# Group norm statistics of eight images moved ahead of the image loop in a two-layer Trainium2 kernel

## The chip, the cores and the metric

The kernel runs on one core of one Trainium2 chip. The metric is the device time of one launch in microseconds (us); the number to predict is the median of the runs of the changed kernel. Lower is better.

## The reference, cut to what matters

The input `x` is 8 images of 8 channels of 256x256 floats. Two residual layers follow each other. The first normalises each image in four groups of two channels and sends it through a Fourier neural operator; the second normalises again and runs a state space scan.

```python
def _gn(v, G=4, eps=1e-5):
    B_, C_, H_, W_ = v.shape
    g = v.reshape(B_, G, C_ // G, H_, W_)
    m = jnp.mean(g, axis=(2, 3, 4), keepdims=True)
    s = jnp.var(g, axis=(2, 3, 4), keepdims=True)
    return ((g - m) / jnp.sqrt(s + eps)).reshape(v.shape)

x = x + _L0_conv_ref(_gn(x), ...)   # fc0, 4 spectral layers, fc1, fc2
x = x + _L1_conv_ref(_gn(x), ...)   # pixel unshuffle, layer norm, scan, shuffle
```

The mean and variance of the first `_gn` depend on `x` alone, so they can be made at any time before the image is used. In `_L0_conv_ref` a linear step (fc0) widens each group, four layers add a low-mode spectral convolution to a 1x1 one, and fc1 (128 hidden units a group), an activation and fc2 end it.

## The kernel before

`fno_stage` (L44) is the first layer and `mamba_stage` the second; a block boundary divides them, so all engines finish the first before the second begins. The change is in `fno_stage` alone. Each engine has a program of its own, with a loop `Fori(0, NB)` over the eight images, and semaphores between them. There is no planner: the order of the work is what is written out.

The setup ahead of the loop clears buffers, loads constants, derives scales on VectorE, fills the lower half of `h` with a constant (L620, one long copy), and splits the weights of fc1 into three pieces (L626 to L637). The last step raises `setup_v` to 9, for which SyncE (L228) and ScalarE wait.

For each image SyncE first loads it dense, as 128 partitions of 4096 floats, into `xc[0]`, which is a part of `scratch` (L231). VectorE takes eight `bn_stats` and a `bn_aggr` (L642, L646), TensorE averages over the partitions of a group with `gblk_s` twice (L365, L367), ScalarE takes a root (L511), and VectorE leaves two numbers a partition in `gnm` (L659, L661). As soon as the `bn_aggr` is done with `xc[0]` (`st_part`), SyncE loads the image again in eight chunks, in another layout, eight transfers for each of input and grid rows taken together (L238, L240). Two buffers of `scratch` alternate: chunk `c` waits until TensorE has read chunk `c - 2` (`fc0_mm`). VectorE normalises a chunk (L668), TensorE multiplies it (L382), ScalarE copies the product into `h` (L516). Four spectral layers follow (SyncE loads `wmix` for each), and then the tail: `h` is split into bf16 pieces (L733 to L739), SyncE copies them into `stack` (again a part of `scratch`, L266), TensorE does fc1 (L403) and fc2 (L418) with ScalarE between them (L530), VectorE adds the residual into `xr` (L748, the last part of `scratch`), and GpSimd loads (L565) and stores (L575) `xr`.

What sets the order at the end of an image is this wait of SyncE, after which its loop comes round to the dense load:

```python
sp.wait_ge(x1_out, (b + 1) * (NRC * G * 16))
stand(sp)
```

`x1_out` counts the landed stores of the result. `z_mm` counts the fc1 products, after the last of which nobody reads `stack`.

Of the kernel before, what the change touches and what calls it, by code (L numbers as in the profile page):

```python
# [43 lines left out]
def fno_stage(nc, ctx_nb, x, x1, grid, ident, gblk, gnsel, dfty, dftx, invy, invx,  # L44
# [4 lines left out]
    with ctx:  # L49
# [3 lines left out]
        def sem(name):  # L53
            return ctx.enter_context(nc.semaphore(name))
# [36 lines left out]
        mv = sb("mv", [128, 2])  # L91
        dev = sb("dev", [128, 2])
        gn = sb("gn", [128, 4])
        gnm = sb("gnm", [128, 2])
        PS = ctx.enter_context(nc.psum_tensor("PSF", [128, 8, BLOCK], F32))

        PART = YBLK * CH
# [48 lines left out]
        const_in = sem("const_in")  # L146
        setup_v = sem("setup_v")
        setup_a = sem("setup_a")
        dense_in = sem("dense_in")
        st_part = sem("st_part")  # L150
        st_sum = sem("st_sum")
        st_v = sem("st_v")
        st_sqrt = sem("st_sqrt")
        xc_in = [sem("xc_in0"), sem("xc_in1")]
        xc_norm = sem("xc_norm")
        fc0_mm = sem("fc0_mm")
# [62 lines left out]
        @block.sync  # L219
        def _(sp):  # L220
            for t, src in CONSTS:
                sp.dma_start(full(t), src).then_inc(const_in, 16)

            sp.wait_ge(setup_v, 1)

            sp.dma_start(w1_raw, w1f).then_inc(w1_raw_in, 16)

            sp.wait_ge(setup_v, 9)  # L228

            with sp.Fori(0, NB) as b:  # L230
                sp.dma_start(xc[0], x_dense[b]).then_inc(dense_in, 16)  # L231

                sp.wait_ge(st_part, 2 * b + 1)
                for c in range(NCHUNK):
                    if c >= 2:
                        sp.wait_ge(fc0_mm, b * NPAIR + (c - 1) * 4)
                    for g in range(G):
                        sp.dma_start(xc[c % 2][QUAD * g:QUAD * g + 4, :],  # L238
                                     x_half[b, 4 * g:4 * g + 4, c * CHUNK:(c + 1) * CHUNK]).then_inc(xc_in[c % 2], 16)
                        sp.dma_start(xc[c % 2][QUAD * g + 4:QUAD * g + 8, :],  # L240
                                     grid[:, c * CHUNK:(c + 1) * CHUNK]).then_inc(xc_in[c % 2], 16)
                with sp.Fori(0, NLAYER) as l:
                    n = b * NLAYER + l

                    sp.wait_ge(o_ready, START + 2 * n)
                    stand(sp)
                    sp.wait_ge(z_used, ZBUF + b * (PIX // BLOCK * G))
                    sp.dma_start(wflat, wsp[l]).then_inc(wmix_in, 16)

                sp.wait_ge(o_ready, START + 2 * (b + 1) * NLAYER)  # L250
                sp.dma_start(w2_s.rearrange("p g m -> p (g m)"), w2f).then_inc(w12_in, 16)

                sp.wait_ge(h_written, START + (b + 1) * HPB)

                first_stack(sp, b, ORDER[0])
                first_stack(sp, b, ORDER[2])

                def move(u, piece):

                    held = pieces_h[piece] if piece < 2 else piece_last(u)  # L260
                    slots = [slot for slot, (hp, _) in enumerate(SLOTS) if hp == piece]

                    sp.wait_ge(piece_ready, b * (NUNIT * 4) + (4 * u + [1, 3, 4][piece]))
                    for slot in slots:
                        for g in range(G):
                            sp.dma_start(stack[u % 2][SROW * slot:SROW * (slot + 1), g, :],  # L266
                                         held[SROW * g:SROW * (g + 1), :]).then_inc(stack_in[g], 16)

                for u in range(1, NUNIT):
                    if u >= 2:  # L270
                        sp.wait_ge(z_mm, b * (PIX // BLOCK * G) + (u - 1) * (UNIT // BLOCK * G))
                        stand(sp)
                    for piece in range(3):
                        move(u, piece)

                sp.wait_ge(x1_out, (b + 1) * (NRC * G * 16))
                stand(sp)
            sp.wait_ge(x1_out, NB * NRC * G * 16)

        def pe_layer(pe, n, hbase):  # L280
# [75 lines left out]
        def _(pe):  # L356
            pe.sem_inc(z_used, ZBUF)
            pe.wait_ge(const_in, 16 * len(CONSTS))
            pe.wait_ge(setup_v, 2)
            with pe.Fori(0, NB) as b:  # L360

                pe.wait_ge(x1_done, AHEAD + b * (PIX // BLOCK))

                pe.wait_ge(st_part, 2 * b + 1)
                nc.tensor.matmul(bank(0)[:, 0:1], gblk_s[:, :], mv[:, 0:1], start=True, stop=True).then_inc(st_sum, 1)  # L365
                pe.wait_ge(st_part, 2 * b + 2)
                nc.tensor.matmul(bank(0)[:, 1:2], gblk_s[:, :], dev[:, 1:2], start=True, stop=True).then_inc(st_sum, 1)  # L367

                pe.wait_ge(st_sqrt, b + 1)
                stand(pe)  # L370
                with pe.Fori(0, NCHUNK // 2) as cc:
                    for c in range(2):
                        pe.wait_ge(xc_norm, b * NCHUNK + cc * 2 + (c + 1))
# [123 lines left out]
        def _(act):  # L497
# [6 lines left out]
            act.wait_ge(setup_a, 1)  # L504
            nc.scalar.activation(spt[:, 12:24], spt[:, 12:24], ACT.Ln, bias=1.0).then_inc(setup_a, 1)

            act.wait_ge(setup_v, 9)
            with act.Fori(0, NB) as b:

                act.wait_ge(st_v, (b + 1) * 3)  # L510
                nc.scalar.activation(gn[:, 2:3], gn[:, 1:2], ACT.Sqrt).then_inc(st_sqrt, 1)  # L511
                with act.Fori(0, NPAIR // 8) as kk:
                    for k in range(8):
                        act.wait_ge(fc0_mm, b * NPAIR + kk * 8 + (k + 1))
# [18 lines left out]
        @block.gpsimd  # L533
        def _(pool):
            with pool.Fori(0, NB) as b:
                with pool.Fori(0, NLAYER) as l:
                    n = b * NLAYER + l

# [17 lines left out]
                stand(pool)  # L556

                def load(c):
                    if c >= 2:
                        pool.wait_ge(x1_out, b * (NRC * G * 16) + (c - 1) * G * 16)  # L560
                        stand(pool)
                    for q in range(2):
                        for yh in range(2):
                            lo = QUAD * (2 * q + yh)
                            pool.dma_start(xr[c % 2][lo:lo + 4, :],  # L565
                                           x_half[b, 8 * q + yh:8 * q + 8:2,
                                                  c * RCHUNK:(c + 1) * RCHUNK]).then_inc(xr_in[c % 2], 16)
# [18 lines left out]
        def _(v):  # L586
# [30 lines left out]
            for l in range(1, NLAYER):  # L617
                v.tensor_scalar(wl_s[:, l, :], wl_s[:, l, :], inv_r[:, l:l + 1], None, ALU.mult)

            v.tensor_copy(h[64:128, :].rearrange("p (y x) -> p y x", x=H),  # L620
                          invx_s[64:128, None, :].to_broadcast([64, HALF, H]))
            v.memset(stats[:, :, :], 0.0)

            v.wait_ge(w1_raw_in, 16)
            w1_flat = w1_s.rearrange("p g m -> p (g m)")
# [11 lines left out]
            v.tensor_copy(w1_flat, w1_acc).then_inc(setup_v, 1)  # L637
            v.wait_ge(setup_v, 9)
            with v.Fori(0, NB) as b:
                v.wait_ge(dense_in, (b + 1) * 16)  # L640
                for j in range(8):
                    m = v.bn_stats(stats[:, j, :], xc[0][:, j * 512:(j + 1) * 512])  # L642
                m.then_inc(st_v, 1)
                v.wait_ge(st_v, b * 3 + 1)
                stand(v)
                v.bn_aggr(mv[:, :], stats[:, :, :].rearrange("p a b -> p (a b)")).then_inc(st_part, 1)  # L646
                v.wait_ge(st_part, 2 * b + 1)
                v.wait_ge(st_sum, 2 * b + 1)
                v.tensor_copy(gn[:, 0:1], bank(0)[:, 0:1])
                v.tensor_tensor(dev[:, 0:1], mv[:, 0:1], bank(0)[:, 0:1], ALU.subtract).then_inc(st_v, 1)  # L650
                v.wait_ge(st_v, b * 3 + 2)
                v.scalar_tensor_tensor(dev[:, 1:2], dev[:, 0:1], dev[:, 0:1], mv[:, 1:2],
                                       ALU.mult, ALU.add).then_inc(st_part, 1)
                v.wait_ge(st_sum, 2 * b + 2)
                v.tensor_scalar(gn[:, 1:2], bank(0)[:, 1:2], 1e-5, None, ALU.add).then_inc(st_v, 1)
                v.wait_ge(st_sqrt, b + 1)
                v.reciprocal(gn[:, 3:4], gn[:, 2:3])

                v.tensor_scalar(gnm[:, 0:1], gn[:, 0:1], gnsel_s[:, 0:1], None, ALU.mult).then_inc(mixv, 1)  # L659
                v.wait_ge(mixv, (b * (2 + 12 * NLAYER)) + 1)  # L660
                v.tensor_scalar(gnm[:, 1:2], gn[:, 3:4], gnsel_s[:, 0:1], gnsel_s[:, 1:2],  # L661
                                ALU.mult, ALU.add).then_inc(mixv, 1)
                v.wait_ge(mixv, (b * (2 + 12 * NLAYER)) + 2)
                stand(v)
                with v.Fori(0, NCHUNK // 2) as cc:
                    for c in range(2):
                        v.wait_ge(xc_in[c], (b * (NCHUNK // 2) + cc + 1) * (2 * G * 16))
                        v.tensor_scalar(xc[c], xc[c], gnm[:, 0:1], gnm[:, 1:2], ALU.subtract,  # L668
                                        ALU.mult).then_inc(xc_norm, 1)
                with v.Fori(0, NLAYER) as l:  # L670
                    n = b * NLAYER + l
# [3 lines left out]
                    v.transpose(G_flat, F1).then_inc(g_ready, 1)  # L675

                    v.wait_ge(f_copied, n + 1)
                    mv0 = b * (2 + 12 * NLAYER) + 2 + l * 12
                    v.wait_ge(wmix_in, (n + 1) * 16)

                    def product(slot, w_part, f_part, lo, hi):
# [1117 lines left out]
```

## Time and profile before

| What | us |
|---|---|
| median of 3 runs | 22172.48 |
| lowest and highest | 22171.16, 22175.89 |
| the profiled execution | 22183.45 |
| its span, first to last instruction | 22181.9 |
| TensorE busy | 15082.6 (68%) |
| VectorE busy | 15451.9 (70%) |
| ScalarE busy | 12729.9 (57%) |
| GpSimd busy | 14619.7 (66%) |

The span is what the profile sees; the execution's time holds 1.55 us more around it. The first layer ends near 8.17 ms of the span, the second fills the rest. In the profile PE is TensorE's matmul, PEld its weight load, DVE VectorE, ACT ScalarE, POOL GpSimd and SP SyncE; a "q" behind the name is the engine's sequencer. A row of the trace gives start and duration in us, engine, line, operation, what it writes and reads with its shape, the count, and in brackets how long the engine sat idle before and what ended that.

### The profile page before, as it was taken

To read this page: it belongs to the slowest core of one execution; us is meant where nothing else is said; L and a number is where in the kernel's file an instruction comes from. 1 tells how busy PE (TensorE), PEld (TensorE's weight loads), DVE (VectorE), ACT (ScalarE), POOL (GpSimd) and SP (SyncE) were. 2 spreads that over 40 slices of the span, in tenths; PEclk is the share of its full clock that TensorE was granted. 3 is DMA by queue.
4 is the path that set the end of the run, shared out by engine and by line. 5 is a ranking of instruction groups with operands and counts; after the bars stand their busy time and mean duration, and the time that the engine had idled before them with its cause. 6 is when DMAs were issued, how large, how long until landed. Compare 5 with 4: busy or idle time off the path is not lost.

```text
span 22181.9 us, 309219 instructions
## 1 busy us (share of the span) xinstructions
PE 15082.6 (68%) x79038; PEld 5555.7 (25%) x79038; DVE 15451.9 (70%) x13830; ACT 12729.9 (57%) x17547; POOL 14619.7 (66%) x7856
## 2 busy tenths in 40 slices
PE   7787877777777856666666666666666666666666
PEld 5261625344352611111111111111111111111111
DVE  3323333333323238999999999999999999999999
ACT  4656555565646555555555555555555555555555
POOL 0202121121202028999999999999999999999999
PEclk9898988888888976767777776777767677676777
DMA  0303121221203034545555455454545555454554
GB/s 24 72 18 75 27 62 38 50 51 38 63 24 73 19 95 154 164 163 161 164 161 165 161 164 164 161 164 162 164 160 165 163 161 164 161 165 163 162 163 155
DMA packets 838848, 2651.29 MB, mean 120 GB/s; under 512 B 172440, under 2 KB 208544, under 8 KB 828832
## 3 DMA queue, kind: packets, MB, share of 16 engines
q1 hardware_dynamic: 768608, 2591.33, 37.4%
q0 software_dynamic: 65536, 33.78, 0.8%
q14 instruction: 1412, 11.57, 0.2%
q10 hardware_dynamic: 2880, 7.87, 0.2%
q8 instruction: 412, 6.75, 0.1%
HBM read 2296.23 MB, written 50.59 MB: 106 GB/s over the span
## 4 chain that ended last, share of the span: by engine, by line
DVE 23%; issue 21%; POOL 10%; ACT 5%; DVEq 2%; PE 1%; POOLq 0%; ACTq 0%; DMA 0%; SPq 0%
DVE hs L1618 16%; POOL hc L1567 7%; DVE drive L1607 6%; POOL drive L1576 3%; ACT PSM L1364 2%; ACT L1364 1%; POOL dtx L1586 1%; DVEq L1617 1%; PE PSM L1215 1%; PE PSM L1198 0%; ACT L1472 0%; DVEq L1615 0%; DVE ta L1641 0%; ACT L1443 0%; ACT wm L1475 0%
## 5 line engine op out<-in xcount | busy, mean ns | idle before, releaser
L1618 DVE TENSOR_TENSOR_SCAN hs<-PSM,carry,drive 128x512 f32<-128x512 f32 x8208 | 9940.2, 1270 | 582.8 <-ACT PSM L1364 382.3
L1567 POOL TENSOR_TENSOR hc<-hs,cb 128x1024 f32<-128x1024 f32 x4104 | 9582.3, 2365 | 607.8 <-DVE hs L1618 583.9
L1198 PE MATMUL PSM<-hc,ident_m 64*64 64x512 f32 x32808 | 6432.4, 870 | 4724.5 <-POOL hc L1567 4723.2
L1364 ACT ACTIVATE PSM<-dt_,a_neg 128x512 f32<-128x512 f32 x8208 | 5575.7, 688 | 4217.6 <-DVE hs L1618 4107.5
L1576 POOL TENSOR_TENSOR drive<-dtx,bb 128x1024 f32<-128x1024 f32 x1539 | 3640.4, 2365 | 0.0
L1198 PEld LDWEIGHTS PSM<-hc,ident_m 64*64 64x64 f32 x32808 | 1224.0, 171 | 9485.8 <-issue 9478.2
L1607 DVE TENSOR_TENSOR drive<-PSM,bb 128x1024 f32<-128x1024 f32 x2565 | 3090.1, 1207 | 465.1 <-ACT PSM L1376 253.6
L540 POOL COPY scratch<-wcur 96x2560 f32<-96x2560 f32 (+1 forms) x96 | 289.4, 3033 | 3809.6 <-ACT wcur L465 2989.9
L530 ACT ACTIVATE Gs<-PSF,b1sp,sp_f 128x1024 f32<-128x1024 f32 x1536 | 1786.4, 1203 | 1064.3 <-PE PSF L403 1035.9
L403 PE MATMUL PSF<-scratch,w_s 120*128 120x512 bf16 x4096 | 1381.1, 431 | 944.5 <-DMA scratch<-h 670.8
L350 PE MATMUL PSF<-h,scratch 128*80 128x256 f32 x8192 | 1814.6, 385 | 83.4 <-DVE scratch L711 83.4
L350 PEld LDWEIGHTS PSF<-h,scratch 128*80 128x80 f32 x8192 | 1755.1, 215 | 146.2 <-DVE scratch L711 98.8
L453 DVE COPY scratch<-PSF 128x640 f32<-128x640 f32 x512 | 422.3, 825 | 1919.8 <-PE PSF L290 1919.8
L748 DVE SCALAR_TENSOR_TENSOR scratch<-PSF,b_s,scratch 128x512 f32<-128x512 f32 x512 | 384.0, 750 | 1938.0 <-PE PSF L418 1857.7
L565 POOL DMA_DIRECT2D scratch<-in_x_dram x1024 | 533.7, 521 | 1532.5 <-DMA x_dram<-scratch 827.1
L575 POOL DMA_DIRECT2D x_dram<-scratch x1024 | 593.0, 585 | 1409.8 <-DVE scratch L748 1282.0
L418 PE MATMUL PSF<-Gs,wmix 128*32 128x512 f32 x6144 | 1200.8, 650 | 5.3 <-ACT z_last L530 5.3
L493 ACT ACTIVATE h<-PSF,spb,sp_r 80x1024 f32<-80x1024 f32 x768 | 923.0, 1203 | 376.6 <-PE PSF L350 374.6
L403 PEld LDWEIGHTS PSF<-scratch,w_s 120*128 120x128 bf16 x4096 | 262.2, 102 | 2455.1 <-issue 1096.0
L1370 ACT COPY carry<-hs 128x4 f32<-128x4 f32 x2051 | 402.4, 196 | 791.5 <-DVE hs L1618 783.6
L382 PE MATMUL PSF<-scratch,w_s 128*80 128x512 f32 x1024 | 513.3, 665 | 296.2 <-DVE scratch L668 296.2
L290 PE MATMUL PSF<-ident_s,h 80*128 80x80 f32 x8192 | 642.8, 236 | 43.5 <-ACT h L493 33.4
(181 smaller groups left out, 13306.2 us busy)
## 6 DMA issues: line engine op xcount, KB each, us to landing
bb<-bc_dram SPq DMA_DIRECT2D x2052, 512.0 KB, 5.0
cb<-bc_dram SPq DMA_DIRECT2D x2052, 512.0 KB, 4.1
scratch<-wmix SPq DMA_DIRECT2D x2480, 80.0 KB
wmix<-in_wsp_dram SPq DMA_DIRECT2D x32, 1200.0 KB, 6.8
scratch<-h SPq DMA_DIRECT2D x480, 80.0 KB
shuf<-x_dram SPq DMA_DIRECT2D x528, 32.0 KB
u<-shuf SPq DMA_DIRECT2D x260, 64.0 KB, 2.7
bc_dram<-bcs SPq DMA_DIRECT2D x65, 256.0 KB, 4.2
```

Of the source, the lines that this page charges most:

```text
L290: m = nc.tensor.transpose(bank(PAIR[t % 3] + xh)[:, CH * i:CH * (i + 1)], h[0:CH, x0:x0 + HALF], ident_s[0:CH, 0:CH])
L350: m = nc.tensor.matmul(PS[0:CH, PAIR[k % 3] + (yy // 2) % 2, (yy % 2) * H:(yy % 2 + 1) * H], rowW[:, yy, :], h[:, H * yy:H * (yy + 1)], st ...
L403: m = nc.tensor.matmul(bank([0, 4][i % 2] + yh), w1_s[0:STACK, 2 * g + yh, :], stack[i // (STEPS // 2)][0:STACK, g, blk * BLOCK:(blk + 1) ...
L418: m = nc.tensor.matmul(PS[lo:lo + QUAD, 6 + blk % 2, :], w2_s[:, 2 * ORDER[s % G] + yh, :], z[s % ZBUF][:, yh * BLOCK:(yh + 1) * BLOCK], s ...
L493: nc.scalar.activation(out, bank(PAIR[k % 3], 2)[0:CH, :], ACT.Silu, scale=sp_r[0:CH, bass.ds(l, 1)], bias=spb[0:CH, bass.ds(l, 1)]).then_ ...
L530: nc.scalar.activation(z[i % ZBUF], bank([0, 4][i % 2], 2), ACT.Silu, scale=sp_f[:, g:g + 1], bias=b1sp[:, g:g + 1]).then_inc(z_act, 1)
L1198: m = nc.tensor.matmul(PS[cols, YB + a, :], ident_m[rows, rows], hc[rows, q % 4, dh, :], start=False, stop=False, skip_group_check=True, t ...
L1364: nc.scalar.activation(decay(q, dh), dt_[:, dh, :], ACT.Exp, scale=a_neg[:, q % PAIRS, 2 * (q // PAIRS) + dh:2 * (q // PAIRS) + dh + 1]).t ...
L1567: nc.gpsimd.tensor_tensor(hc[:, q % 4, :, :], hs[:, q % 4, :, :], row_of(cb, q), ALU.mult).then_inc(hc_done, 1)
L1576: nc.gpsimd.tensor_tensor(drive[:, q % 4, :, :], dtx[:, :, :], row_of(bb, q), ALU.mult).then_inc(px_done, 1)
L1607: v.tensor_tensor(drive[:, q % 4, :, :], dtx_p, row_of(bb, q), ALU.mult).then_inc(bx_done, 1)
L1618: v.tensor_tensor_scan(hs[:, q % 4, dh, :], decay(q, dh), drive[:, q % 4, dh, :], carry[:, q, dh:dh + 1], ALU.mult, ALU.add).then_inc(scan ...
```

## The change

The statistics of all images are made in the setup, each from its own dense load into `h` (eight slices of 4096 columns), which is not in use yet. They stand ahead of the long copy into the lower half of `h`. `gnm` gets a slot for each image, and the normalising instruction takes its scalars from `gnm[:, b]` by the loop's register. SyncE's chunk loads of an image wait for `z_mm` of the image before, in the place of `x1_out`; the wait for `x1_out` stands between the chunk loads and the layers, and GpSimd gets one at the head of an image.

```diff
-        gnm = sb("gnm", [128, 2])
+        gnm = sb("gnm", [128, NB, 2])
...
-        dense_in = sem("dense_in")
+        dense_in = [sem(f"dense_in{b}") for b in range(NB)]
+        gn_step = sem("gn_step")
...
             sp.dma_start(w1_raw, w1f).then_inc(w1_raw_in, 16)
+            for b in range(NB):
+                sp.dma_start(h[:, b * CHUNK:(b + 1) * CHUNK], x_dense[b]).then_inc(dense_in[b], 16)
             sp.wait_ge(setup_v, 9)
             with sp.Fori(0, NB) as b:
-                sp.dma_start(xc[0], x_dense[b]).then_inc(dense_in, 16)
-                sp.wait_ge(st_part, 2 * b + 1)
+                sp.wait_ge(z_mm, b * (PIX // BLOCK * G))
+                stand(sp)
                 for c in range(NCHUNK):
...
+                sp.wait_ge(x1_out, b * (NRC * G * 16))
+                stand(sp)
                 with sp.Fori(0, NLAYER) as l:
...
-                sp.wait_ge(x1_out, (b + 1) * (NRC * G * 16))
-                stand(sp)
             sp.wait_ge(x1_out, NB * NRC * G * 16)
...
 # TensorE: the two products of each image, in a plain loop ahead of its Fori
+            for b in range(NB):
                 pe.wait_ge(st_part, 2 * b + 1)
                 nc.tensor.matmul(bank(0)[:, 0:1], gblk_s[:, :], mv[:, 0:1], ...).then_inc(st_sum, 1)
                 pe.wait_ge(st_part, 2 * b + 2)
                 nc.tensor.matmul(bank(0)[:, 1:2], gblk_s[:, :], dev[:, 1:2], ...).then_inc(st_sum, 1)
...
 # ScalarE: the eight roots, ahead of its wait for setup_v and its Fori
+            for b in range(NB):
+                act.wait_ge(st_v, (b + 1) * 3)
+                nc.scalar.activation(gn[:, 2:3], gn[:, 1:2], ACT.Sqrt).then_inc(st_sqrt, 1)
...
 # GpSimd
             with pool.Fori(0, NB) as b:
+                pool.wait_ge(x1_out, b * (NRC * G * 16))
+                stand(pool)
...
 # VectorE, ahead of the copy into h[64:128]
+            for b in range(NB):
+                v.wait_ge(dense_in[b], 16)
+                for j in range(8):
+                    m = v.bn_stats(stats[:, j, :], h[:, b * CHUNK + j * 512:b * CHUNK + (j + 1) * 512])
...              # the chain that stood in the Fori, unchanged, its last two steps on gn_step
+                v.tensor_scalar(gnm[:, b, 1:2], gn[:, 3:4], gnsel_s[:, 0:1], gnsel_s[:, 1:2],
+                                ALU.mult, ALU.add).then_inc(gn_step, 1)
+            v.wait_ge(gn_step, 2 * NB)
             v.tensor_copy(h[64:128, :].rearrange("p (y x) -> p y x", x=H),
                           invx_s[64:128, None, :].to_broadcast([64, HALF, H]))
-            v.memset(stats[:, :, :], 0.0)
...
-                        v.tensor_scalar(xc[c], xc[c], gnm[:, 0:1], gnm[:, 1:2], ALU.subtract,
+                        v.tensor_scalar(xc[c], xc[c], stat(0), stat(1), ALU.subtract,
                                         ALU.mult).then_inc(xc_norm, 1)
```

## Rows read from the trace of the kernel before

**Rows 1.** The page: span, busy time of each engine.

```profile
span 22181.9 us, 309219 instructions
PE 15082.6 (68%) x79038; PEld 5555.7 (25%) x79038; DVE 15451.9 (70%) x13830; ACT 12729.9 (57%) x17547; POOL 14619.7 (66%) x7856
```

**Rows 2.** Waits of SyncE, 0 to 8200 us: us in total, times, longest.

```profile
SPq L204 <- DMA x_dram<-scratch: 229.7, 8, 29.6
SPq L238 <- DVE mv L646: 103.0, 8, 13.0
```

**Rows 3.** Timeline of TensorE at the end of the first image.

```profile
1047.05 0.60 PE L403 MATMUL PSF<-scratch,w_s 120*128 120x512 bf16 x2 [0.20 <-ACT Gs L530]
...
1049.71 0.60 PE L418 MATMUL PSF<-z_last,wmix 128*32 128x512 f32 x2
```

**Rows 4.** Timeline of SyncE's issues, same place.

```profile
1059.42 0.36 SPq L231 DMA_DIRECT2D scratch<-in_x_dram  x1
1072.96 0.29 SPq L238 DMA_DIRECT2D scratch<-in_x_dram  x1
```

**Rows 5.** Timeline of VectorE, same place.

```profile
1050.40 0.75 DVE L748 SCALAR_TENSOR_TENSOR scratch<-PSF,b_s,scratch 128x512 f32<-128x512 f32 x1 [3.25 <-PE PSF L418]
1067.57 4.84 DVE L642 BATCH_NORM_STATS2 stats<-scratch 128x6 f32<-128x512 f32 x8 [16.42 <-DMA scratch<-in_x_dram]
...
1085.16 2.41 DVE L668 TENSOR_SCALAR scratch<-scratch,gnm 128x4096 f32<-128x4096 f32 x1 [9.30 <-DMA scratch<-in_grid_dram]
1091.72 2.41 DVE L668 TENSOR_SCALAR scratch<-scratch,gnm 128x4096 f32<-128x4096 f32 x1 [4.16 <-DMA scratch<-in_grid_dram]
```

**Rows 6.** Timeline of TensorE at the end of the seventh image.

```profile
7143.63 0.60 PE L403 MATMUL PSF<-scratch,w_s 120*128 120x512 bf16 x2 [0.20 <-ACT Gs L530]
```

**Rows 7.** Timeline of SyncE's issues, same place.

```profile
7169.15 0.29 SPq L238 DMA_DIRECT2D scratch<-in_x_dram  x1
```

**Rows 8.** Timeline of the setup and of the first image's head, all engines.

```profile
12.01 0.33 SPq L226 DMA_DIRECT2D scratch<-in_w1f_dram  x1
...
18.54 17.22 DVE L620 COPY h<-Gs 64x32768 f32<-64x32768 f32 x1
...
44.94 0.69 DVE L637 CAST w_s<-scratch 128x1024 bf16<-128x1024 f32 x1
...
45.90 0.36 SPq L231 DMA_DIRECT2D scratch<-in_x_dram  x1
53.95 4.84 DVE L642 BATCH_NORM_STATS2 stats<-scratch 128x6 f32<-128x512 f32 x8 [8.31 <-DMA scratch<-in_x_dram]
...
59.34 0.34 SPq L238 DMA_DIRECT2D scratch<-in_x_dram  x1
...
62.17 0.27 DVE L661 TENSOR_SCALAR gnm<-gn,gnsel_s 128x1 f32<-128x1 f32 x1 [0.25 <-DVE gnm L659]
```

**Rows 9.** DMA issues, 0 to 8200 us: count, size, median us to landing.

```profile
scratch<-in_x_dram SPq DMA_DIRECT2D x8, 2048.0 KB, 8.0
scratch<-in_w1f_dram SPq DMA_DIRECT2D x1, 512.0 KB, 3.2
```

**Rows 10.** Busy by stretch: length, each engine's busy us, PEclk, DMA share, GB/s.

```profile
47.90:52.90 5.00, 0.00 (x0) 0.00 (x0) 0.00 (x0) 0.00 (x0) 0.00 (x0) 1.00 0.89 370
59.40:71.00 11.60, 1.14 (x4) 0.96 (x4) 1.15 (x7) 0.20 (x1) 0.00 (x0) 1.00 0.25 60
```

**Rows 11.** DMA queues, 1047.8 to 1059.4 us: packets, MB, share of 16 engines.

```profile
q0 software_dynamic: 226, 0.12, 6.4%
```

**Rows 12.** Line L733, 700 to 1060 us: duration ns min/median/max of its sequencer.

```profile
L733 DVEq FUSED_REGOPS  x12: 57/57/57, 725.2 to 1007.4; - x12
```

**Rows 13.** Timeline of VectorE in the second layer, one row a chunk.

```profile
11401.83 0.67 DVE L1647 TENSOR_TENSOR fin<-xres,PSM 128x512 f32<-128x512 f32 x1
...
11616.84 0.68 DVE L1647 TENSOR_TENSOR fin<-xres,PSM 128x512 f32<-128x512 f32 x1
...
11828.97 0.67 DVE L1647 TENSOR_TENSOR fin<-xres,PSM 128x512 f32<-128x512 f32 x1
```

More of the change, by code:

```diff
@@ L359, in _ @@
             pe.wait_ge(setup_v, 2)
-            with pe.Fori(0, NB) as b:
-                pe.wait_ge(x1_done, AHEAD + b * (PIX // BLOCK))
+            for b in range(NB):
                 pe.wait_ge(st_part, 2 * b + 1)
@@ L367, in _ @@
                 nc.tensor.matmul(bank(0)[:, 1:2], gblk_s[:, :], dev[:, 1:2], start=True, stop=True).then_inc(st_sum, 1)
-                pe.wait_ge(st_sqrt, b + 1)
+            with pe.Fori(0, NB) as b:
+                pe.wait_ge(x1_done, AHEAD + b * (PIX // BLOCK))
                 stand(pe)
@@ L505, in _ @@
             nc.scalar.activation(spt[:, 12:24], spt[:, 12:24], ACT.Ln, bias=1.0).then_inc(setup_a, 1)
+            for b in range(NB):
+                act.wait_ge(st_v, (b + 1) * 3)
+                nc.scalar.activation(gn[:, 2:3], gn[:, 1:2], ACT.Sqrt).then_inc(st_sqrt, 1)
             act.wait_ge(setup_v, 9)
             with act.Fori(0, NB) as b:
-                act.wait_ge(st_v, (b + 1) * 3)
-                nc.scalar.activation(gn[:, 2:3], gn[:, 1:2], ACT.Sqrt).then_inc(st_sqrt, 1)
                 with act.Fori(0, NPAIR // 8) as kk:
@@ L558, in load @@
                 def load(c):
-                    if c >= 2:
-                        pool.wait_ge(x1_out, b * (NRC * G * 16) + (c - 1) * G * 16)
-                        stand(pool)
+                    pool.wait_ge(x1_out, b * (NRC * G * 16) + max(c - 1, 0) * G * 16)
+                    stand(pool)
                     for q in range(2):
@@ L618, in _ @@
                 v.tensor_scalar(wl_s[:, l, :], wl_s[:, l, :], inv_r[:, l:l + 1], None, ALU.mult)
+            for b in range(NB):
+                v.wait_ge(dense_in[b], 16)
+                for j in range(8):
+                    m = v.bn_stats(stats[:, j, :], h[:, b * CHUNK + j * 512:b * CHUNK + (j + 1) * 512])
+                m.then_inc(st_v, 1)
+                v.wait_ge(st_v, b * 3 + 1)
+                v.bn_aggr(mv[:, :], stats[:, :, :].rearrange("p a b -> p (a b)")).then_inc(st_part, 1)
+                v.wait_ge(st_part, 2 * b + 1)
+                v.wait_ge(st_sum, 2 * b + 1)
+                v.tensor_copy(gn[:, 0:1], bank(0)[:, 0:1])
+                v.tensor_tensor(dev[:, 0:1], mv[:, 0:1], bank(0)[:, 0:1], ALU.subtract).then_inc(st_v, 1)
+                v.wait_ge(st_v, b * 3 + 2)
+                v.scalar_tensor_tensor(dev[:, 1:2], dev[:, 0:1], dev[:, 0:1], mv[:, 1:2],
+                                       ALU.mult, ALU.add).then_inc(st_part, 1)
+                v.wait_ge(st_sum, 2 * b + 2)
+                v.tensor_scalar(gn[:, 1:2], bank(0)[:, 1:2], 1e-5, None, ALU.add).then_inc(st_v, 1)
+                v.wait_ge(st_sqrt, b + 1)
+                v.reciprocal(gn[:, 3:4], gn[:, 2:3])
+                v.tensor_scalar(gnm[:, b, 0:1], gn[:, 0:1], gnsel_s[:, 0:1], None, ALU.mult).then_inc(gn_step, 1)
+                v.wait_ge(gn_step, 2 * b + 1)
+                v.tensor_scalar(gnm[:, b, 1:2], gn[:, 3:4], gnsel_s[:, 0:1], gnsel_s[:, 1:2],
+                                ALU.mult, ALU.add).then_inc(gn_step, 1)
+            v.wait_ge(gn_step, 2 * NB)
             v.tensor_copy(h[64:128, :].rearrange("p (y x) -> p y x", x=H),
                           invx_s[64:128, None, :].to_broadcast([64, HALF, H]))
-            v.memset(stats[:, :, :], 0.0)
             v.wait_ge(w1_raw_in, 16)
@@ L639, in _, with stat @@
             with v.Fori(0, NB) as b:
[L640 to L664, printed above, removed]
+                def stat(i):
+                    return gnm[:, bass.ds(b, 1), i:i + 1].rearrange("p a s -> p (a s)")
                 with v.Fori(0, NCHUNK // 2) as cc:
@@ L677, in _ @@
                     v.wait_ge(f_copied, n + 1)
-                    mv0 = b * (2 + 12 * NLAYER) + 2 + l * 12
+                    mv0 = b * (12 * NLAYER) + l * 12
                     v.wait_ge(wmix_in, (n + 1) * 16)
```

## The prediction

> **What bounds the kernel now.** I read the page first. Over the whole span no engine is full: VectorE is busy for 15451.9 of 22181.9 us, TensorE for 15082.6 [rows 1]. That is a mean over two layers of different kinds, and the diff touches only the first, so the share of the span says nothing of its worth. I went on to the waits of SyncE, because the change moves what SyncE waits for. Two of them matter: it waits eight times, 103.0 us in all, for the `bn_aggr` of L646 before it may load the chunks, and eight times, up to 29.6 us, for landed stores of the result [rows 2]. Then I read the end of the first image engine by engine. The last fc1 product starts at 1047.05 and takes 0.60, so TensorE has done with `stack` at 1047.65, and its last fc2 ends at 1050.31 [rows 3]. VectorE's last residual ends at 1051.15. After that nothing computes until the dense load lands: SyncE issues it at 1059.42, when the stores have landed [rows 4], VectorE starts the statistics at 1067.57, the first chunk load is issued at 1072.96, and the first chunk is normalised at 1085.16 [rows 4, 5]. So from 1051.15 to 1085.16 the kernel hangs on one string: store landing, dense load, statistics, chunk load. This stretch is latency; no busy share shows it, and it is there between each two images, seven times.
>
> **What the change takes out of the loop.** The chunk loads of the next image now wait for the last fc1 product. Before, they came 1072.96 - 1047.65 = 25.31 us after it at the first image's end, and 7169.15 - 7144.23 = 24.92 us at the seventh's [rows 3, 4, 6, 7]; over all seven the mean is 25.06 (24.54 to 25.55), 175.4 us in sum. SyncE has issued all its piece copies by then and stands at that wait, so it reacts at once: from the end of the last setup step, 44.94 + 0.69 = 45.63, to the issue that waited for it, 45.90, is 0.27 us [rows 8], 7 x 0.27 = 1.9 us in all. What is late next? The first chunk was normalised 12.2 us after its first issue [rows 4, 5]; from 1047.9 that makes 1060.1, which is 9 us behind the last residual (1051.15). TensorE and VectorE are therefore free before the chunk lands, the load stays the thing waited for, and the 25 us go in full. The displaced wait for `x1_out`, now ahead of the layers, comes after the whole of fc0 (eight chunks of about 12 us), long after 1059.42, and costs nothing; if that cover were gone it would cost the 12 us from 1047.65 to 1059.42. Behind it on SyncE are only the `wmix` loads. GpSimd's new wait at the head of the image stands before work that waits for the layers anyway. The products, root and statistics no longer part the tail from the head; ScalarE's table load for the root was made ahead of its wait and hidden, so its going counts nothing.
>
> **What the early loads may collide with.** They now fly beside the last stores. The software queue took 6.4% of 16 engines over 11.6 us in that stretch, 0.064 x 16 x 11.6 = 11.9 engine-us [rows 11]. The chunk loads keep about a quarter of the engines busy, four of sixteen (its second row) [rows 10]. If all store packets fell on those four, they would add 11.9 / 4 = 3.0 us to a landing; if none did, 0; spread over sixteen it is 0.7. I take 0.7, since the store rows show nothing of a few engines being full: 7 x 0.7 = 5.2 us, with 0 and 21 as the ends. The Trainium skill, page "DMA: Bandwidth & Descriptors", section "Issuing engines are not separate DMA queues", speaks against a free overlap: transfers of SyncE and GpSimd end up on the same sixteen DMA engines and interleave. By that rule the 5.2 us are owed, without it none, and the sum would be 5 us better.
>
> **The normalising instruction** now takes its scalars by a register. There are 64 of them; of each pair of chunks only the first is on the path (the second of a pair is normalised while TensorE still works at the first), so 32 count. The nearest row is the register work ahead of L733, 57 ns [rows 12]. Two such would be 0.1 us, 32 x 0.1 = 3.2 us. The ends are 0, if they run before the wait, and 0.3 each, 9.6 us.
>
> **What it adds to the setup.** VectorE ended its small steps at 18.54 before the long copy. Now it first waits for image 0. A dense load alone takes 8.0 us, the fc1 weights ahead of it 3.2 for a quarter of the bytes [rows 9]. The middle of a dense load runs at 370 GB/s or more (its first row) [rows 10], so the 0.5 MB ahead of it add about 1.2 us: 12.4 + 8.0 + 1.2 = 21.6 for the first statistics (18.54 is no bound then; with nothing ahead it would be 20.4). One image's chain, from `bn_stats` at 53.95 to the last `gnm` step's end at 62.44, is 8.49 us [rows 8]; the next image's `bn_stats` follows its last step closely, and I take 8.4. The next loads come in order behind the first, at 2.1 MB / 370 GB/s = 5.7 us each, and even at 8.0 each they would stay ahead of 8.4, so VectorE's chain sets the pace: 21.6 + 8 x 8.4 = 88.8. Then come the copy and the splitting of the weights as before, 45.63 - 18.54 = 27.1 us [rows 8]: 115.9. With 0.27 for SyncE the first chunk load is issued at 116.1, against 59.34 before [rows 8], so +56.8 us. That loads of one queue land in order, and not all together at the end, is read from the chunks: 16 transfers are issued without a break, and the first eight are used 6.6 us before the second eight [rows 5]. Were they not in order, 16.8 MB at 370 GB/s would hold the first statistics until about 60, 38 us more; this is the upper end. Nothing hides the setup chain, as all engines wait for it.
>
> The same skill page, section "Measured (HBM→SBUF, 128 partitions, SWDGE, issued from GpSimd)", gives 79.0 us of DMA time for 16 MB, which would be 9.9 us an image, over the 8.4: an estimate by that page has the loads set the pace and the setup some 14 us longer, so the sum would stand at about -95. The rate in the trace (370 GB/s) makes it 45 us, and I go by the trace.
>
> **The sum:** -175.4 + 1.9 + 5.2 + 3.2 + 56.8 = -108.3 us. Against the profiled execution, 22183.45 us (span 22181.9 and 1.55 around it), that gives 22075.2. This execution stood 11.0 us over the median of the runs, 22172.48; the runs are what is compared, so I put the sum to the median: 22064.
>
> **The rivals.**
> - *The setup costs more, not the boundary less.* All eight dense loads land together: -108.3 + 38 = -70, 22102. Against it is the order of the chunks. Chance 0.08.
> - *The early chunk loads gain only from the dense load, because they are held up until the stores have landed* (1059.42). Then a boundary saves 1072.96 - 1059.42 = 13.5 us, 95 in all, and the sum is -95 + 60 = -35: 22138, within the bound of no change. For it: both are in `scratch` and on the same DMA engines. Against: stores take 6.4% of them. Chance 0.06.
> - *The other side: the second layer gets slower.* VectorE, TensorE, ScalarE and GpSimd all get a longer straight piece ahead of the loops, so that every later loop body lies elsewhere in the instruction stream. The second layer's chunks, 64 of them, follow each other at 215.0 us or, for some, 212.1 [rows 13]; so something of about 3 us can come and go in a chunk. If each chunk gained 3 us, that is +192, net +84: 22256. It decides from 108 / 64 = 1.7 us a chunk. Against it: the long and the short distance stand side by side in one body of code, so they are no sign of where it lies. Chance 0.04.
> - *The change does nothing* at the boundary, since the first chunk would still be waited for by something that comes at 1085: no row of any engine between 1051 and 1085 is outside the string. The setup alone would then cost 60: 22232. Chance 0.02.
>
> **How the numbers follow.** The forecast has 0.80. Its own ends: 20.4 for the first statistics, no collision and no register cost give -175.4 + 1.9 + 55.6 = -118, 22054; collision 21, registers 9.6 and the late dense loads give -175.4 + 1.9 + 21 + 9.6 + 56.8 + 38 = -48, 22124. The second layer's placement may add or take some 10 us. I give 22035 to 22115. A measurement tells this kernel from no change at 0.2%, 44 us: faster is below 22128, slower above 22217. Faster 0.88 (forecast, first rival), same 0.07, slower 0.05.
>
> **What would show each step.** In the profile after, SyncE's first chunk load of an image stands within 0.5 us of the last L403 of the one before, and the first normalising about 12.2 to 13 us behind it, at some 60 us from the tail's start in place of 85; the statistics run in steps of 8.4 us from about 21.6 with no DMA wait between them; the long copy starts near 89, the first chunk load near 116. The period of an image falls by about 24 us, and the second layer's length (first to last instruction behind the boundary) stays within 10 us. I am wrong if the chunk loads land more than 16 us after issue, if the statistics wait for DMA, or if the second layer's chunk period moves.

## The result, and the profile after

The changed kernel takes 21909.86 us (median of 4 runs, 21891.4 to 21922.96), the kernel before 22174.18 (4 runs). The ratio is 0.988, 95% interval 0.9868 to 0.9892: 264 us faster, where 108 were forecast and the range ended at 22035. The prediction was wrong in size.

The page of the changed kernel, span and busy time; beside [rows 1] no engine's busy time moved by more than 13 us:

```profile
span 21908.8 us, 309219 instructions
...
PE 15069.7 (69%) x79038; PEld 5548.6 (25%) x79038; DVE 15452.4 (71%) x13829; ACT 12735.9 (58%) x17572; POOL 14619.3 (67%) x7856
```

So of the 273.1 us by which the span fell nearly all are idle time. The first issue of the second layer (SyncE's first load of its constants) divides them. Line L1086 of the kernel before, and the same line, L1088, of the kernel after, each line's own instructions:

```profile
L1086 SPq DMA_DIRECT2D ident_m<-in_ident_dram x1: 362/362/362, 8179.6 to 8179.6; - x1
```

```profile
L1088 SPq DMA_DIRECT2D ident_m<-in_ident_dram x1: 363/363/363, 8059.9 to 8059.9; - x1
```

The first layer lost 119.7 us, near the 108.3 of the sum. The second layer, of which the diff touches no line, lost 14002.3 - 13848.9 = 153.4 us. That is the miss.

**The first layer after.** TensorE, SyncE and VectorE at the end of the first image, the answer to [rows 3 to 5]. TensorE:

```profile
1109.12 1.26 PE L404 MATMUL PSF<-scratch,w_s 120*128 120x512 bf16 x4
```

SyncE:

```profile
1110.65 0.30 SPq L240 DMA_DIRECT2D scratch<-in_x_dram  x1
```

VectorE:

```profile
1113.28 0.75 DVE L750 SCALAR_TENSOR_TENSOR scratch<-PSF,b_s,scratch 128x512 f32<-128x512 f32 x1 [3.24 <-PE PSF L419]
1123.01 2.41 DVE L670 TENSOR_SCALAR scratch<-scratch,gnm 128x4096 f32<-128x4096 f32 x1 [8.98 <-DMA scratch<-in_grid_dram]
```

From the end of the last fc1 product (1109.12 + 1.26 = 1110.38) to the chunk load it is 0.27 us, in the place of 25.31, and from there to the first normalising 12.36 us, in the place of 12.20. Over all seven boundaries the first distance sums to 1.8 us (175.4 before) and the second to 86.2 (85.2 before). VectorE's timeline of the setup, the answer to [rows 8]:

```profile
20.47 4.84 DVE L625 BATCH_NORM_STATS2 stats<-h 128x6 f32<-128x512 f32 x8 [1.95 <-DMA h<-in_x_dram]
...
28.62 4.84 DVE L625 BATCH_NORM_STATS2 stats<-h 128x6 f32<-128x512 f32 x8
...
85.24 17.22 DVE L645 COPY h<-Gs 64x32768 f32<-64x32768 f32 x1
...
111.49 0.69 DVE L661 CAST w_s<-scratch 128x1024 bf16<-128x1024 f32 x1
```

The statistics start at 20.47 and follow each other without a DMA wait, eight in 64.8 us, 8.1 each; the first chunk load is issued at 112.60, against 59.34 before.

**The second layer.** What ended VectorE's idle time before L1607, its product for the scan, over the whole kernel before (us, times):

```profile
  ACT PSM L1376: 253.6, 65
  issue: 170.6, 66
  DVE hs L1618: 38.0, 44
```

and before the same line, L1609, after:

```profile
  ACT PSM L1378: 253.4, 65
  issue: 29.7, 23
  DVE hs L1620: 26.5, 32
```

"issue" is time in which the engine waited for nothing that the profile shows. 141 of the 153 us went from there. Where it stood shows in VectorE's timeline across the jump back of its loop over chunks, before:

```profile
16137.40 0.67 DVE L1647 TENSOR_TENSOR fin<-xres,PSM 128x512 f32<-128x512 f32 x1
16137.98 2.46 DVE L1618 TENSOR_TENSOR_SCAN hs<-PSM,carry,drive 128x512 f32<-128x512 f32 x2
16141.28 1.22 DVE L1607 TENSOR_TENSOR drive<-PSM,bb 128x1024 f32<-128x1024 f32 x1 [0.83 <-DVE hs L1618]
16145.45 1.23 DVE L1607 TENSOR_TENSOR drive<-PSM,bb 128x1024 f32<-128x1024 f32 x1 [2.95 <-issue]
```

and after:

```profile
15932.28 0.66 DVE L1649 TENSOR_TENSOR fin<-xres,PSM 128x512 f32<-128x512 f32 x1
15932.86 2.45 DVE L1620 TENSOR_TENSOR_SCAN hs<-PSM,carry,drive 128x512 f32<-128x512 f32 x2
15936.13 2.36 DVE L1609 TENSOR_TENSOR drive<-PSM,bb 128x1024 f32<-128x1024 f32 x2 [0.82 <-DVE hs L1620]
```

The loop's body starts with the first of the two products. Before, VectorE stood for 2.95 us between the first and the second in the turn shown, and for 2.76 us on average in the 55 turns that a jump back leads to (55 x 2.76 = 152 us); after, the two run on. A chunk in the loop took 215.4 us before and takes about 212.8 after. The last chunk of each image is a straight copy of the body behind the loop, with no jump back, and takes 212.1 in both kernels in nearly all images; that is the short distance of [rows 13], which the prediction saw and took for no sign of the place. At the head of that copy VectorE runs from the scans into both products without a pause, in the kernel before too:

```profile
11616.84 0.68 DVE L1647 TENSOR_TENSOR fin<-xres,PSM 128x512 f32<-128x512 f32 x1
11617.42 2.46 DVE L1618 TENSOR_TENSOR_SCAN hs<-PSM,carry,drive 128x512 f32<-128x512 f32 x2
11619.78 2.34 DVE L1607 TENSOR_TENSOR drive<-PSM,bb 128x1024 f32<-128x1024 f32 x2
```

### The profile page after: what moved, and what is told of

Same layout as the page of the kernel before. It is cut to its first block, busy times and chain, and to the rows that moved or that the text cites. A ratio compares the mean times of both kernels' runs of the same rounds, so it can differ in the third digit from the quotient of the medians.

```text
span 21908.8 us, 309219 instructions
## 1 busy us (share of the span) xinstructions
PE 15069.7 (69%) x79038; PEld 5548.6 (25%) x79038; DVE 15452.4 (71%) x13829; ACT 12735.9 (58%) x17572; POOL 14619.3 (67%) x7856
## 4 chain that ended last, share of the span: by engine, by line
DVE 24%; issue 20%; POOL 10%; ACT 4%; DVEq 2%; PE 1%; POOLq 0%; DMA 0%; SPq 0%; ACTq 0%
DVE hs L1620 17%; POOL hc L1569 7%; DVE drive L1609 6%; POOL drive L1578 3%; ACT PSM L1366 1%; ACT L1366 1%; PE PSM L1200 1%; POOL dtx L1588 1%; DVEq L1619 1%; PE PSM L1217 0%; ACT L1474 0%; ACT L1445 0%; DVEq L1617 0%; DVEq L1608 0%; DVE ta L1643 0%
## 5 line engine op out<-in xcount | busy, mean ns | idle before, releaser
L1609 DVE TENSOR_TENSOR drive<-PSM,bb 128x1024 f32<-128x1024 f32 x2565 | 3063.9, 1198 | 312.3 <-ACT PSM L1378 253.4
```

Of the source, the lines that this page charges most:

```text
L1609: v.tensor_tensor(drive[:, q % 4, :, :], dtx_p, row_of(bb, q), ALU.mult).then_inc(bx_done, 1)
```

## The experiments

Seven runs each change one thing; the eighth puts together what they teach. The second layer alone (span less the first issue of its constants) tells most: it took 13998 to 14002 us in the kernel before, b_others, a_dve144 and b_headwait, and 13843 to 13855 us in the changed kernel and the other five; nothing lay between. In the built program the loop over chunks of the second layer starts at instruction 325 of VectorE's program before and at 437 after: 112 further, since the statistics are written out eight times in the setup. Its body is 540 instructions long.

### b_dve112: the loop moved as the change moves it

```diff
             v.sem_inc(bx_done, START)
+            for _ in range(112):
+                stand(v)
             v.memset(zero16[:, :], 0.0)
```

> The kernel before, with 112 more instructions (semaphore increments that nobody waits for) at the head of VectorE's program of the second layer. The changed kernel has 112 more VectorE instructions ahead of the loop over chunks of that layer, so this puts that loop where the changed kernel has it, and touches nothing else. Theory A (where VectorE's long loop body lies in its instruction stream sets a stall at its back edge): a chunk falls from 215.4 to about 212.8 us, the idle time before L1607 put down to issue from 170.6 to about 30 us, the second layer from 14002 to about 13850, the whole to about 22025. Rival B (another engine's shift, or the state in which the first layer leaves the memories, did it): 22174 within 10 us plus at most 5 for the added instructions. Rival C (the statistics ahead of the loop did it in some way through the first layer): as B.

Measured: 22035.17 us, ratio 0.9934 (0.9915 to 0.9954), 145 us under the 22179.86 of the kernel before in these runs. The second layer went from 14002 to 13855 us in the profile, the idle time from 170.6 to 40.5:

```profile
  ACT PSM L1376: 254.7, 65
  issue: 40.5, 27
```

Theory A holds, and C falls: this one move, with nothing of the change, gives the second layer's gain.

### a_dve144: the changed kernel with its loop moved on

> The changed kernel with 144 such instructions at the same place, which puts VectorE's chunk loop 256 instructions behind where the kernel before has it. Theory A with a stream that is fetched in steps of a fixed size that divides 256: the stall comes back, a chunk takes about 215.4 us, and the time is 21910 + 150 = 22060, which is the forecast (22064) by another way. Rival B or C: 21910 within 20. If A holds but the step has another length, the chunk lies somewhere else between 212.1 and 217 us.

Measured: 22067.32 us, ratio 0.995 (0.993 to 0.9969), 157 us over the changed kernel. VectorE's idle time before L1609:

```profile
  ACT PSM L1378: 253.8, 65
  issue: 167.5, 64
```

The stall is back, at 256 instructions from its old place. This is the change with the stall left in, and it is 112.5 us faster than the kernel before, where 108.3 were forecast. So near an agreement is partly luck, as the first layer of one and the same code differs by up to 15 us between executions: here it ended at 8071.1 us, in the changed kernel at 8059.9.

### b_others: the other four engines moved, VectorE not

> The kernel before with the other four engines' programs of the second layer moved as the change moves them: 11 added instructions on TensorE, 8 on ScalarE, 8 on SyncE, 3 on GpSimd, none on VectorE. Theory A: no change, 22174 within 10 us, chunk 215.4 us. Rival B: 22025.

Measured: 22164.71 us, ratio 0.9995 (0.9985 to 1.0005); the idle time before the product stays. Rival B falls.

```profile
  ACT PSM L1380: 253.7, 65
  issue: 175.0, 67
```

### b_dve8 and b_dve240: how near must the border be

The edit is that of b_dve112 with 8 and with 240 in the place of 112.

> The kernel before with 8 added instructions at the head of VectorE's program of the second layer, in the place of 112. In its trace the stall of 2.95 us stands between the first and the second L1607 of the loop body, which are three instructions apart. Theory A1 (a fixed border in the instruction stream lies just behind the loop's first instructions; after the jump back VectorE has almost nothing to do until the piece behind the border has come): 8 instructions more put the loop's head behind that border, and the stall goes as with 112: 22035 within 15, chunk 212.8. Theory A2 (the stall shrinks in proportion to how far the loop is moved): 8 of 112 give a fourteenth of the gain: 22165. The Trainium skill (Runtime: NRT & Kernel Launch, the section on the instruction RAM) says that an engine's instructions are fetched in blocks of 256, which would be the border's distance.

> The kernel before with 240 added instructions at the same place, which puts the loop's head 16 instructions ahead of where it was, seen in steps of 256. A1: some 20 instructions, about 7 us of scans, now stand between the jump and the border, more than the 3 us of the stall: the stall goes, 22035 within 15 and up to 5 more for the added instructions themselves. A2 (proportional, with a period of 256): the loop is as badly placed as before, 22160 or more.

Measured: 22020.63 us (ratio 0.9933, 0.9916 to 0.995) and 22033.14 us (0.9936, 0.9919 to 0.9953); idle time put down to issue 20.8 and 26.4 us. VectorE at the jump back in b_dve8:

```profile
16038.39 2.45 DVE L1618 TENSOR_TENSOR_SCAN hs<-PSM,carry,drive 128x512 f32<-128x512 f32 x2
16041.64 2.35 DVE L1607 TENSOR_TENSOR drive<-PSM,bb 128x1024 f32<-128x1024 f32 x2 [0.81 <-DVE hs L1618]
```

Eight instructions do all that 112 do, and so do 240, which in steps of 256 are a move of 16 the other way. Theory A2 falls, A1 stands: the placement was good at all three other places tried (8, 112 and 240 on) and bad again at 256. If the step is 256, the bad window is shorter than 24 instructions, as 8 one way and 16 the other are outside it. The places tried fit steps of 128, 64 or 32 as well, and 325 is a count in the built program, so the runs show distances and not where a border lies. The kernel before lay in the window by chance.

In the 10 us around the jump (16137 to 16147) the trace of before has packets of the instruction queue (packets, MB, share):

```profile
q14 instruction: 5, 0.04, 1.2%
```

One of them flies between the two products of that turn, in 16143.4 to 16143.9, and none after it until the second product starts at 16145.45. Over all 55 turns behind a jump back the second product starts 1.59 us after the end of the last such packet (1.43 to 1.66), while its distance from the first product varies from 2.96 to 4.56 us; at the head of the eight straight copies no such packet flies between the products. In b_dve8 the last packet ends just as late, 2.5 us after the first product's start (2.65 in the kernel before), and VectorE doesn't stand. This fits a piece of the program that is brought after each jump in either case, where the place decides whether VectorE has work in hand until it is there. The row doesn't name the engine whose instructions a packet holds; that they are VectorE's is argued from this fixed distance, and that the stall hangs on the place in the stream is shown by the runs.

The Trainium skill, page "Runtime: NRT & Kernel Launch", section "Instruction fetch mechanics", says that an engine's instructions come in blocks of 256 by a DMA queue of its own, that crossing a block's border is mostly hidden, and that a taken branch to a place outside the two blocks at hand has to wait for the fetch. The trace agrees in the straight copy, which shows no stall, and at the jump back over 540 instructions in the bad place, with 2.76 us a turn; in the good places the same jump shows no more than a pause of 0.82 us. The 256 fits a_dve144 and b_dve240.

### a_x1wait: the boundary's two parts taken apart

```diff
-                sp.wait_ge(z_mm, b * (PIX // BLOCK * G))
+                sp.wait_ge(x1_out, b * (NRC * G * 16))
                 stand(sp)
                 for c in range(NCHUNK):
```

> The changed kernel with SyncE's chunk loads waiting for the landed stores of the image before, as its dense load did, in the place of the last fc1 product; the statistics stay in the setup. By the prediction's boundary step the loads come 11.8 us later at each of seven boundaries (1059.4 in the place of 1047.65): +82 us, 21992, with the second layer unchanged. If the early loads were held up by the stores anyway (the second rival of the prediction), no change: 21910 within 20.

Measured: 21972.14 us (ratio 0.9908, 0.9889 to 0.9928), 62 us over the changed kernel and not 82. The first boundary, TensorE's last fc1 product and SyncE's load:

```profile
1106.90 0.61 PE L404 MATMUL PSF<-scratch,w_s 120*128 120x512 bf16 x2 [0.20 <-ACT Gs L531]
```

```profile
1116.27 0.30 SPq L240 DMA_DIRECT2D scratch<-in_x_dram  x1
```

The load stands 8.76 us behind the last fc1 product (1107.51), 62.9 us over seven boundaries, in the place of the 11.8 each that I had read from before. So the early loads are not held up by the stores, and the second rival falls. But 3 us of what I had called store landing are something else.

### b_headwait: the missing 3 us

```diff
             with sp.Fori(0, NB) as b:
+                sp.wait_ge(x1_out, b * (NRC * G * 16))
+                stand(sp)
                 sp.dma_start(xc[0], x_dense[b]).then_inc(dense_in, 16)
...
-                sp.wait_ge(x1_out, (b + 1) * (NRC * G * 16))
-                stand(sp)
```

> The kernel before with SyncE's wait for the landed stores moved from the end of its image loop to the head of the next turn, ahead of the dense load; nothing else. In the kernel before the dense load is issued 5.7 us after the last store's issue, while in the run a_x1wait, where the same wait stands at the head, 2.6 us. Theory D (the jump back of SyncE's long loop has a stall of its own of some 3 us, which comes after the wait in the kernel before and beside it here): 7 x 3 = -21 us, 22155, and the dense load is issued about 2.7 us after the last store. Rival E (the stores land later in the kernel before for another reason): no change, 22175 within 10.

Measured: 22152.16 us, ratio 0.9989 (0.998 to 0.9999), so -24 where -21 was expected. The times alone hardly carry it (22145 to 22175 us, against 22165 to 22189 for the kernel before); the distance in the trace does. GpSimd's last stores and SyncE's dense load at the first boundary; in the kernel before the same stores end at 1053.86 and the load is at 1059.42 [rows 4], 5.56 us later:

```profile
1056.96 2.06 POOL L575 DMA_DIRECT2D x_dram<-scratch  x4 [3.47 <-DVE scratch L748]
```

```profile
1061.44 0.36 SPq L233 DMA_DIRECT2D scratch<-in_x_dram  x1
```

Here it is 2.42. Over seven boundaries the mean falls from 5.37 to 2.59 us, and the distance from the last fc1 product to the first chunk load from 175.4 to 155.4 us in sum. So 2.8 us lie between SyncE's wait and the next load when the jump back stands between them, and they are gone when it is made while waiting. Why the jump back takes so long no run shows. The change hides it as well, since SyncE is at the head of its next turn long before the last fc1 product.

### c_best: a setup that hides its own additions

The changed kernel with the weights split ahead of the statistics; the averages, root and scales made once for all eight images; rows 96 to 127 of `h` written by ScalarE; and VectorE's loop of the second layer kept at instruction 437.

```diff
             for b in range(NB):
                 v.wait_ge(dense_in[b], 16)
...
+                if b:
+                    v.wait_ge(st_v, b)
+                    v.bn_aggr(mv8[:, b - 1, :], ...).then_inc(st_part, 1)
...
-            v.tensor_copy(h[64:128, :]..., invx_s[64:128, None, :]...)
+            def lower(b):        # ScalarE
+                act.wait_ge(st_part, b + 1)
+                nc.scalar.copy(h[96:128, b * CHUNK:(b + 1) * CHUNK]..., invx_s[96:128, None, :]...)
```

> The changed kernel with a shorter setup: the weights of fc1 are split first, so the first chunk loads are issued near 28 us and fly behind the dense loads; the eight bn_stats groups follow each other, with one chain of averages, root and scales for all eight images behind them; ScalarE writes rows 96 to 127 of h a slice at a time, as each slice's statistics are done, in the place of VectorE's long copy of 17.2 us. VectorE's chunk loop of the second layer stands where the changed kernel has it (55 added instructions). The statistics should run from 28 to 28 + 8 x 5 = 68 us, the chain ends near 71, and the first chunk is normalised there and not at 124.4: -53 us, 21857 within 20. If the dense loads hold up the chunk loads beyond 71 (16.8 MB at 370 GB/s is 45 us from 12.4, so 58, and 6 to 12 us for the chunk): no more than 5 us above that. If the setup is off the path for another reason: 21910.

Measured: 21842.21 us, ratio 0.9852 (0.9835 to 0.9868), 68 us under the changed kernel and 333 under the kernel before. VectorE's timeline:

```profile
72.88 0.20 DVE L671 RECIPROCAL z_last<-z_last 128x8 f32<-128x8 f32 x1 [2.49 <-ACT z_last L519]
73.11 0.29 DVE L673 TENSOR_SCALAR gnm<-z_last,gnsel_s 128x8 f32<-128x8 f32 x1
74.07 4.74 DVE L685 TENSOR_SCALAR scratch<-scratch,gnm 128x4096 f32<-128x4096 f32 x2 [0.67 <-DVE gnm L673]
```

The first chunk is normalised at 74.07, 50.3 us earlier than in the changed kernel and 3 us later than expected: the root waits behind a copy and a table load of ScalarE, which the forecast left out. Both chunks have landed by then and are taken without a gap, but the third waits the longer for it (98.23 us, against 149.64 in the changed kernel), so that hardly anything of it is kept: at the image's last chunk the lead is 52.6 us (154.87 against 207.45). That is the setup's part of the 68 us. The rest is about the 15 us by which first layers of one code differ, and stays open.

## Why the prediction was wrong, point by point

1. *What the boundary gives back* (-175.4 + 1.9): right, 175.4 went to 1.8. The mechanism behind 3 of the 25 us was misread. I took 1047.65 to 1059.42 for store landing; 2.8 us of it went with SyncE's jump back (b_headwait). The sum was not hurt, as the change removes both, but the second rival's saving was priced 3 us a boundary too low.
2. *Collision with the stores* (+5.2): measured +1.0 over seven boundaries. The rule of the Trainium skill that transfers of all issuing engines interleave on the same DMA engines (page "DMA: Bandwidth & Descriptors", section "Issuing engines are not separate DMA queues") made next to no difference here.
3. *Register work* (+3.2): not separable. With the setup and boundary terms as measured the first layer comes to -173.6 + 1.0 + 53.2 = -119.4, and the trace has -119.7. That they meet to 0.3 us is luck: with a_dve144's first layer, which is the same code, it would be -108.5.
4. *Setup* (+56.8): measured 124.35 - 71.16 = +53.2 at the first normalising. The first dense load landed at 20.47 and not 21.6, so the weights ahead of it cost it nothing, and an image took 8.1 and not 8.4 us. The term for the weights (1.2 us) was also a little small by its own rate: 0.5 MB at 370 GB/s are 1.4. The loads never set the pace: from 20 to 50 us they ran at 423 to 433 GB/s. So the estimate by the 79.0 us for 16 MB (the Trainium skill, page "DMA: Bandwidth & Descriptors", section "Measured (HBM→SBUF, 128 partitions, SWDGE, issued from GpSimd)") did not hold here, and the trace's 370 GB/s was nearer.
5. *The second layer stays as it is*: this is the step that failed. The third rival named the place (every later loop body lies elsewhere in the instruction stream) and gave it 0.04, but only as a loss, and the range allowed it 10 us. It was -153.4. The evidence lay in [rows 13]: 215.0 and 212.1 us for the same work. I called it "no sign of where it lies", since both bodies stand in one program. The opposite follows: one is reached by a jump back, the other is not. Had I opened VectorE's timeline there, an idle time that nothing explains would have stood in each of the 55 turns behind a jump back, 2.76 us on average and 152 us in all, and a change that moves this loop by 112 instructions could only keep the stall or lose it. The forecast should have had two values, 22064 and about 21910. The range had a flaw of its own: its upper end, 22115, lies below the 22124 that the working gives.

## What to carry to other kernels

A change that adds or drops instructions ahead of a long loop moves that loop in its engine's instruction stream, and this alone can be worth more than the change: compare the turn that is reached by a jump back with the straight copy of the same body, and look for idle time put down to issue in the first instructions of the loop. Judge an edit after padding both kernels to the same place (here 8 harmless instructions bring 0.7%). Put a wait at the head of a loop and not at its end, so that the jump back is made while waiting.

## What the runs showed of the hardware that I had not expected

- VectorE's loop of 540 instructions stalls 2.76 us a turn on average when its head lies badly, and not when it lies 8 or 112 instructions further or 240 (16 back, modulo 256); at 256 from the bad place it stalls again (112 + 144). Shorter steps that divide 256, down to 32, fit these places too.
- A pause of 0.82 us at the jump back is there in the good places too, and absent in the straight copy.
- Packets of the instruction queue fly after each jump back in good places and bad; in the bad place VectorE goes on 1.59 us after the last of them.
- SyncE's jump back of its image loop in the first layer costs 2.8 us when it stands between the wait and the next load.
- First layers of the same code differ between executions: it ended at 8179.6, 8178.8, 8175.7, 8164.0 and 8165.0 us in five profiles that share it. Differences under 15 us in it are not to be read from one profile each.
